# First two stages of a graph network: source indices turned earlier, gathers ahead of the K scatter, first loads of the edge stage without waits, K in five parts, no GpSimd drain at block ends

## What was changed

In the first block the transposes of the source indices move from behind all queries into the query loop, to t == 2G. The destination rows begin 18 queries late instead of 10, and the keys begin later among them. VectorE fetches the turned sources ahead of all the destination rows. GpSimd gathers four groups of Q instead of three, and all of them ahead of the K scatter, where the third group came behind it. In the edge block the loads of local ranks in the first turn no longer wait, and the copy of K is loaded in five parts of which the last comes behind the fourth (before, the fourth part held the rest). TensorE reads the bases and turns the attributes of the next group between the expansion and the scores of a group, and the first and last turn stand outside the loop. All ten blocks are opened with `no_gpsimd_drain=True`.

```diff
-AHEAD = 3
+AHEAD = 4
...
-            block = st.enter_context(nc.Block())
+            block = st.enter_context(nc.Block(no_gpsimd_drain=True))
...
-                for g in range(AHEAD - 1):
+                for g in range(AHEAD):
                     gather(g)
                 pool.wait_ge(s_pos, 1)
                 for t in range(T):
...
-                gather(AHEAD - 1)
                 pool.wait_ge(s_kst, 16 * T)
...
-                EARLY = 2 * G
+                EARLY = 3 * G + 3
                 for t in range(T):
                     query(t)
                     if t >= EARLY:
...
                         dst_row(t - EARLY)
                     if t % G == G - 1 and t // G + 2 < NG:
                         turn_normed(t // G + 2)
-                pe.wait_ge(s_srcf, 1)
-                pe.wait_ge(s_par_kept, 1)
-                for u in range(G):
-                    last = nc.tensor.transpose(psP[0:ET, u * NK:(u + 1) * NK], src_gf[:, u * ET:(u + 1) * ET], ident[0:NK, 0:NK])
-                last.then_inc(s_srcT, 1)
-                pe.wait_ge(s_q0e, T + 2)
-                for n in range(EARLY):
-                    dst_row(T - EARLY + n)
-                    if n % 2:
-                        key(n // 2)
+                    if t == 2 * G:
+                        pe.wait_ge(s_srcf, 1)
+                        pe.wait_ge(s_par_kept, 1)
+                        for u in range(G):
+                            last = nc.tensor.transpose(psP[0:ET, u * NK:(u + 1) * NK], src_gf[:, u * ET:(u + 1) * ET], ident[0:NK, 0:NK])
+                        last.then_inc(s_srcT, 1)
+                for n in range(T - EARLY, T):
+                    dst_row(n)
+                    if n % 4 == 0:
+                        if n == 2 * 4:
+                            pe.wait_ge(s_q0e, T + 2)
+                        key(n // 4 - 2)
...
-                ends(range(T - 2 * G))
                 v.wait_ge(s_srcT, 1)
                 nc.vector.tensor_copy(src_t[0:ET, 0:NK], psP[0:ET, 0:J].rearrange("p (u k) -> p k u", u=G)).then_inc(s_srck, 1)
-                ends(range(T - 2 * G, T))
+                ends(range(T))
...
-            K_GROUPS = (0, 1, 2, 3)
+            K_GROUPS = (0, 1, 2, 3, 4)
...
-                load_locals(0, 0)
                 sp.wait_ge(s_eaz, 2)
                 for g in range(1, GI):
+                    load_locals(0, g - 1, reused=False)
                     load_ea(0, g, True)
                     load_k(sp, g)
-                    load_locals(0, g)
+                load_k(sp, GI)
+                load_locals(0, GI - 1)
...
+                def groups(i, first_turn=False, last_turn=False):
+
+                    first = named_bases(i, 0)
                     for g in range(GI):
...
+                        expand(i, g, first, first_turn)
+                        if g + 1 < GI:
+                            first = named_bases(i, g + 1)
+                            turn_attributes(i, g + 1)
+                        elif not last_turn:
+                            turn_attributes(i + 1, 0)
+                        edge_scores(i, g)
+                        count_sources(i, g)
```

More of the change, by code:

```diff
@@ L678, in build @@
         s_loc = [sem1(f"locals{g}_loaded") for g in range(GI)]
-        s_kp = [sem1(f"k_parts{n}_loaded") for n in range(4)]
+        s_kp = [sem1(f"k_parts{n}_loaded") for n in range(5)]
         s_free, s_ead, s_eae, s_es, s_esk = (sem1(n) for n in ("rows_free", "ea_turned", "ea_fetched", "edge_score_done",
@@ L739, in load_ea, with load_locals @@
                         sp.sem_inc(s_ea[g], 16)
-                def load_locals(i, g):
-                    sp.wait_ge(s_kt, i * GI + g + 2)
-                    sp.wait_ge(s_kta, i * GI + g + 2)
+                def load_locals(i, g, reused=True):
+                    if reused:
+                        sp.wait_ge(s_kt, i * GI + g + 2)
+                        sp.wait_ge(s_kta, i * GI + g + 2)
                     sp.dma_start(loc[:, (g + 1) % GI, :], locals_[bass.ds((i * GI + g + 1) * G * E, G * E)]
@@ L844, in _ @@
                 pe.wait_ge(s_webd, 32)
-                with pe.Fori(0, EITER) as i:
-                    for g in range(GI):
[L847 to L884, removed]
@@ new lines, in named_bases, with turn_attributes @@
+                def named_bases(i, g):
+                    return nc.values_load_multi_w_load_instructions(
+                        base_i[0:1, bass.ds(i * GI * BW + g * BW, G)], engines=[mybir.EngineType.PE], min_val=0, max_val=KB - CB,
+                        skip_runtime_bounds_check_because="a base is a rank below N_NODES, rounded down to its row of R ranks")[1]
+                def turn_attributes(i, g):
+                    pe.wait_ge(s_ea[g], 48 * (i + 1))
+                    pe.wait_ge(s_eae, i * GI + previous_use(g, 2, GI) + 1 + GI)
+                    for n in range(3):
+                        w = min(128, G * ED - n * 128)
+                        last = nc.tensor.transpose(psE[0:w, g % 2, n * E:(n + 1) * E], ea[:, g, n * 128:n * 128 + w], ident[:])
+                    last.then_inc(s_ead, 1)
@@ new lines, in expand @@
+                def expand(i, g, first, first_turn):
+                    pe.wait_ge(s_kt, i * GI + g + 1 + GI)
+                    pe.wait_ge(s_kta, i * GI + g + 1 + GI)
+                    if first_turn:
+                        pe.wait_ge(s_kp[g], 48)
+                    elif g == 0:
+                        pe.wait_ge(s_kp[GI], 48)
+                    for m, (a, b) in enumerate(BANKS):
+                        pe.wait_ge(s_kfree, (i * GI + g) * 3 + m + 1)
+                        for u in range(a, b):
+                            for c in range(CB):
+                                last = nc.tensor.matmul(psK[:, m, (u - a) * D:(u - a + 1) * D],
+                                                        oh_k[:, K_SLOT[g], c, u * E:(u + 1) * E],
+                                                        kp[:, bass.ds(first[u] + c, 1), :].rearrange("p a d -> p (a d)"),
+                                                        start=(c == 0), stop=(c == CB - 1))
+                        last.then_inc(s_kx, 1)
@@ new lines, in edge_scores @@
+                def edge_scores(i, g):
+                    pe.wait_ge(s_eae, i * GI + g + 1 + GI)
+                    pe.wait_ge(s_esk, i * GI + previous_use(g, 2, GI) + 1 + GI)
+                    for n in range(3):
+                        w = min(128, G * ED - n * 128)
+                        last = nc.tensor.matmul(psS[:, g % 2, n * 2 * H:n * 2 * H + w // ED * H],
+                                                eaT[0:w, g, n * E:(n + 1) * E], we2[0:w, 0:w // ED * H],
+                                                start=True, stop=True)
+                    last.then_inc(s_es, 1)
@@ new lines, in count_sources @@
+                def count_sources(i, g):
+                    pe.wait_ge(s_oh, i * GI + g + 1)
+                    for u in range(G):
+                        last = nc.tensor.matmul(psC[0:P, 0:T], oh_lo[:, g, u, :], oh_hi[:, g, u, :], start=False, stop=False,
+                                                skip_group_check=True)
+                    last.then_inc(s_ohu, 1)
+                def groups(i, first_turn=False, last_turn=False):
+                    first = named_bases(i, 0)
+                    for g in range(GI):
+                        expand(i, g, first, first_turn)
[6 more added lines that the diff above has]
+                        count_sources(i, g)
@@ L885, in _ @@
+                turn_attributes(0, 0)
+                groups(0, first_turn=True)
+                with pe.Fori(1, EITER - 1) as i:
+                    groups(i)
+                groups(EITER - 1, last_turn=True)
                 nc.tensor.matmul(psC[0:P, 0:T], zb[:], zb[:, 0:T], start=False, stop=True,
```

## What the kernel has to compute

```python
x = x + L0_gnn(layernorm(x), edge_index, edge_attr_64, Wq, Wk, Wv, We, Wo, bo)
x = x + L0_ffn(layernorm(x), ...)
x = x + L1_gnn(layernorm(x), W1, W2, b, src, dst)
x = x + L1_ffn(layernorm(x), ...)

# L0_gnn
Q = (x @ Wq).reshape(N, 8, 32)
K = (x @ Wk).reshape(N, 8, 32)
V = (x @ Wv).reshape(N, 8, 32)
score = (Q[src] * K[tgt]).sum(axis=-1) * scale + edge_attr @ We
```

## The kernel as it stood

| | before |
|---|---|
| time, median of 3 runs | 2402.39 us (2397.36 to 2403.34) |
| profiled execution | 2408.03 us, span 2406.3 us |
| PE busy | 1825.5 us (76%) |
| PE weight loads busy | 1543.2 us (64%) |
| DVE busy | 1255.7 us (52%) |
| ACT busy | 903.1 us (38%) |
| POOL busy | 1182.6 us (49%) |
| L785 POOL gathers of Q in the edge block, x405 | 399.2 us, mean 986 ns |
| L867 PE expansion of K, x1680 | 289.8 us, mean 330 ns |

### One profiled run, no edit

The page is one execution under the profiler, slowest core; times in us unless marked ns, Lnnn a source line. Parts: engine busy times, 40 slices in busy tenths (PEclk is TensorE's granted clock), DMA queues, the critical chain, the costliest instruction groups (busy, mean ns, idle before and its releaser), DMA issues. The chain is left out here.

```text
span 2406.3 us, 39699 instructions
## 1 busy us (share of the span) xinstructions
PE 1825.5 (76%) x12108; PEld 1543.2 (64%) x12109; DVE 1255.7 (52%) x2596; ACT 903.1 (38%) x1905; POOL 1182.6 (49%) x1175
## 2 busy tenths in 40 slices
PE   5527978888853888699930878887858649999995
PEld 4425756666643556599930767676646649999995
DVE  6427977776757521211136877777746752222221
ACT  4325755555531443333424222222211233334341
POOL 1675777777721200244516777777750014444452
PEclk9858987877876998799965999999978669999998
DMA  4386655555562110476767766666630377777674
GB/s 119 105 178 167 168 154 154 154 151 150 149 139 68 44 43 22 129 200 193 201 156 201 232 220 231 215 225 226 215 120 0 107 230 199 196 198 193 193 195 133
DMA packets 224072, 383.39 MB, mean 159 GB/s; under 512 B 38181, under 2 KB 167748, under 8 KB 223764
## 3 DMA queue, kind: packets, MB, share of 16 engines
q1 hardware_dynamic: 158988, 243.83, 33.0%
q0 software_dynamic: 64160, 136.38, 22.7%
q10 hardware_dynamic: 840, 2.16, 0.3%
HBM read 287.62 MB, written 98.35 MB: 160 GB/s over the span
## 5 line engine op out<-in xcount | busy, mean ns | idle before, releaser
L785 POOL DMA_INDIRECT qr<-q_rows,src_t x405 | 399.2, 986 | 145.1 <-issue 120.7
L1918 POOL DMA_INDIRECT fr<-f_rows,src_i x381 | 360.4, 946 | 160.2 <-issue 111.8
L1938 PE MATMUL psP<-f_part,onehot 125*128 125x256 bf16 x2925 | 358.1, 286 | 84.0 <-DVE onehot L1964 84.0
L1938 PEld LDWEIGHTS psP<-f_part,onehot 125*128 125x128 bf16 x2925 | 297.1, 102 | 138.3 <-DVE onehot L1964 92.7
L867 PE MATMUL psK<-kp,oh_k 126*128 x1680 | 289.8, 330 | 90.3 <-DVE qr L935 52.7
L867 PEld LDWEIGHTS psK<-kp,oh_k 126*128 126x128 bf16 x1680 | 191.8, 114 | 184.8 <-issue 106.5
L1976 DVE SCALAR_TENSOR_TENSOR psA<-psA,same,fr 128x256 f32<-128x256 f32 x420 | 206.6, 492 | 93.0 <-DMA fr<-f_rows,src_i 61.6
L2046 ACT ACTIVATE acc<-psA 128x1280 f32<-128x1280 f32 x84 | 103.9, 1237 | 328.6 <-DVEq L1979 322.4
L1668 ACT ACTIVATE m1hT<-m1psH,m1par 128x128 f32<-128x128 f32 x448 | 128.1, 368 | 252.0 <-PE m1psH L1688 252.0
L1688 PEld LDWEIGHTS m1psH<-m1xT,m1w 128*128 128x128 f32 x1792 | 210.4, 193 | 2.8
L1688 PE MATMUL m1psH<-m1xT,m1w 128*128 128x128 f32 x1792 | 210.6, 276 | 0.0
(11 more groups left out here) (477 smaller groups left out, 2731.8 us busy)
## 6 DMA issues: line engine op xcount, KB each, us to landing
m1w<-in_L_ffn_W_dram SPq DMA_DIRECT2D x56, 1024.0 KB, 6.3
run_rows<-acc SPq DMA_DIRECT2D x84, 640.0 KB, 3.5
m0w<-in_L_ffn_Wd_dram SPq DMA_DIRECT2D x32, 1024.0 KB, 5.4
loc<-locals_ SPq DMA_DIRECT2D x85, 157.5 KB
ea<-in_edge_attr_dram SPq DMA_DIRECT2D x84, 140.0 KB
w_all<-in_L_ffn_W_dram SPq DMA_DIRECT2D x8, 1024.0 KB
m1b<-in_L_ffn_b_dram SPq DMA_DIRECT2D x56, 128.0 KB, 3.0
qr<-q_rows,src_t POOLq DMA_INDIRECT x420
```

Of the source, the lines that this page charges most:

```text
L785: nc.gpsimd.indirect_dma_start(out=qr[:, n % GQ, u, :], out_offset=None, in_=q_rows, in_offset=bass.IndirectOffsetOnAxis(ap=src_t[:, n, u: ...
L1918: nc.gpsimd.indirect_dma_start(out=fr[:, n % GI, u, :], out_offset=None, in_=f_rows, in_offset=bass.IndirectOffsetOnAxis(ap=src_i[:, n * G ...
L1938: last = nc.tensor.matmul(psP[:, k % 2, 0:D], onehot[:, k % 2, t, :], f_part[:, c, t, :], start=(t == 0 and c == 0), stop=(t == T - 1 and ...
```

## A guess before measuring

The prediction took the edge block to be bound by GpSimd. Its terms, +1.5 us at that block's start, -2.5, -1 and -3 us inside it and -5 us for drains, sum to -10 us: 2392 us, range 2380 to 2402.

## Measured

Faster: a run takes 0.66% less time than it did.

The changed kernel takes 2386.27 us (median of 8 runs, 2383.59 to 2393.41) beside 2402.60 us for the kernel before (8 runs, 2397.36 to 2415.87). The ratio is 0.9934, with a 95% interval of 0.9914 to 0.9953: faster by 0.66%, some 16 us. That is inside the predicted range and on the predicted side.

What follows compares the result with a forecast made beforehand.

Steps and rivals of the forecast that it cites:

- The term of the drains: Ends of blocks: half a microsecond saved at each of ten boundaries, -5 us; the 4.42 us boundary holds one drain.
- the end of the edge block follows GpSimd's one long stop: Edge block: its end moves with the moment group 3 is done, 205.37 us before; GpSimd never waits again after that.
- The start of the edge block: First block's end: gathers begin 2 to 3 us earlier, but a scatter landing, some 4 us, is awaited; +1.5 us.
- ends near where it did: First block, GpSimd's work: the 2.44 us gap before the scatter goes, five gathers of about 1.25 us are added.
- The strongest way to slower: K's scatter starts after twenty gathers, ends 6 us later; loads stay saturated, drains cost nothing: 2408 us; slower had chance 0.06.
- Inside the edge block: Edge block up to group 3's end: -2.5 us from splitting K, -1 us from missing waits, about -3 us from fewer gathers.
- The two halves of the sum: Edge block: K split and missing waits, -2.5 and -1 us; five 128 KB gathers fewer on full DMA engines, about -3 us.
- -5 us for both blocks together: First and edge blocks: +1.5 us at the edge block's start, then -2.5, -1 and about -3 us inside it.

## Looking back

### Why the prediction was right, and where its sum was wrong

**The main cause.** The gain is the drain of GpSimd at the ends of blocks. With the drains alone taken out of the kernel before, the time is 2383.66 us beside 2400.13 us, ratio 0.992; with the drains put back into the changed kernel it is 2401.36 us, ratio 1.0006. The 16 us hang on that one flag, and the rewritten first and edge blocks together add nothing to it that can be measured. That the forecast of 2392 us (-10 us) came near 2386.27 us is in part luck: two of its terms were off in opposite directions.

**The term of the drains was a third of its size.** The forecast gave half a microsecond to each of ten boundaries, 5 us; measured were 16 us. It took the boundaries as alike, and looked at one only. A drain costs where GpSimd's last work is what ends the block. Behind the two experts' blocks, where the last accumulating scatter must land, the way from its issue to the next block fell from 7.19 to 2.55 us and from 8.65 to 2.58 us, 10.7 us together; without the drain in those two places alone the time fell from 2403.61 to 2390.58 us. At the end of the first block the drain held all engines until GpSimd had issued the gathers of the third group, which no other engine needs before the next block: without it, in the otherwise unchanged kernel, the edge block began at 130.83 us instead of 136.41, and 5.2 us of that reached the end of GpSimd's longest stop. This share was not isolated by a time of its own. At the third block's end the boundary shrank as well, but nothing of it is left one block on: third and fourth block together took 254.0, 254.2 and 256.6 us in the three profiles with a drain there and 253.7 to 258.4 us in the five without; why was not isolated. At the end of the second block, where GpSimd had been idle for long, there was little to win (8.20 us from the last store's issue to the next block before, 7.80 after; 7.75 us with the drains alone taken out).

**That the end of the edge block follows GpSimd's one long stop: right in kind.** This stop ends when VectorE is done with group 3, whose buffer group 11 is gathered into. GpSimd issues 365 gathers behind it without another long wait, in 471.5 us before and 466.6 us after. The forecast expected no change of this stretch, and nearly 5 us of change are there: it took 468.8 to 471.5 us in the three profiles with both blocks as before and 466.2 to 466.8 us in the three with both as changed.

**The start of the edge block: wrong, +1.5 us forecast.** It began at 141.29 us, 4.9 us later than before even without the drain. Without drains in both, the new first block costs 10.5 us of start (130.83 to 141.29); with drains in both, 8.7 us (136.41 to 145.06). The step that failed is that GpSimd's work "ends near where it did". Its last scatter ended at 136.99 us, where the last one was at 126.31 us and the last gather at 132.63 us. The gathers started 1.1 us earlier, not 2 to 3. Twenty gathers stood ahead of the first scatter instead of ten, and where it had waited 2.44 us for K, K now waited for it: it moved from 87.46 to 97.73 us. The old boundary also did not hang on the gathers in themselves: K's scatters had landed at about 130 us, and only the drain tied the block's end to the gathers behind them. The later destination rows cost too: with the scatter put between the gathers it still started only at 92.18 us, behind a wait of 10.39 us for VectorE, where the old order without drains has 87.22 us. The strongest way to slower that the prediction named, a scatter that ends 6 us later, thus came true with 10.7 us; it did not make the kernel slower, since the drains did not cost nothing, as that rival had it.

**Inside the edge block: -6.5 us forecast, -6.9 us measured.** From the block's start to the end of the stop it was 68.96 us before and 62.06 us after. The two halves of the sum are borne out in kind. With the old edge block and the new first one it is 68.0 us, so five K parts, the loads without waits and TensorE's new order are worth 5.9 us together; with the old first block and the new edge block it is 66.8 us, so 4.7 us go with the six gathers fewer that are issued beside K's loads (3 us forecast, for five). These two do not simply add (69.3, 68.0, 66.8 and 62.1 us for the four combinations without drains). All of this is from single profiles: a second one of the old pair of blocks, with their drains, has 72.3 us, and one of the new pair, with its drains, 61.9 us. The DMA engines are full there, with a share of busy time of 1.03 to 1.04. The Trainium skill's page "DMA: Bandwidth & Descriptors", in "Queues, rings and completion order", says that each DMA engine takes turns between the queues that have work for it. No row here shows the turns, but what was measured fits: when ten gathers were moved behind the scatter, the block started 5.8 us earlier and the stop still ended at 203.37 us, where it had ended at 203.35.

**So the first two blocks cancel.** Ratios to the kernel before, drains out everywhere:

| | old edge block | new edge block |
|---|---|---|
| old first block | 0.992 (0.9893 to 0.9946) | 0.9931 (0.99 to 0.9961) |
| new first block | 0.9971 (0.995 to 0.9993) | 0.9934 (0.9914 to 0.9953) |

A new first block costs some 11 us of time under the old edge block (2394.95 us beside 2383.66), and the new edge block wins 9 us of that back (2386.27 us); the new pair does not beat the old one. The forecast had -5 us for both blocks together. The total came out within its range because this term was too favourable by about 5 us and that of the drains too small by 10 us or more.

**What stays open.** Why the gathers behind the stop take 2 to 5 us less with both blocks new was not isolated. Of the 365, 11 to 13 are over 1.2 us long there, and 18 to 25 with both blocks old; with one block new the stretch takes 468.6 and 468.3 us, hardly less than the 468.8 us at the low end of the old pair. Nor was each part of the edge block's change tried by itself. With the drains in, the profile of the new pair reached its third block at 696.00 us and two of the old pair at 700.85 and 701.94 us, while the medians show no difference. And the mixed kernel with the old first block and the new edge block reached its third block at 688.28 us, 5.2 us ahead of the changed kernel, without being faster by its median: the later blocks, whose code is the same, differ between profiles (the block of the second layer's products took 159.8 to 166.9 us).

### What to carry to other kernels

Look at every block's end and ask which engine's work ends it, and whether a barrier awaits more than the data that the next block reads. If semaphores already guard the landings, a drain on top can be pure time: here it cost 4 to 6 us where GpSimd was last (4.64 and 6.07 us behind the experts, some 4 us behind K's scatters) and nothing that could be seen where GpSimd had long been idle. Count it boundary by boundary, by the distance from its last issue to the next block's first instruction. And before work is moved ahead of a scatter that a block must await, check when the scatter's data are ready: here they had been ready some 2 us after the tenth gather, and with ten more gathers and later destination rows the next block began 10.5 us later (5.8 us of it came back when the ten were put behind the scatter).

### What the runs showed of the hardware

- Behind an accumulating scatter that a semaphore awaits, a drain of GpSimd made the way from the last issue to the next block 4.6 to 6.1 us longer: 7.19 and 8.65 us with it, 2.4 to 2.7 us without it, in the six kernels that leave it out there. With it put back, it was 7.15 and 8.63 us.
- Behind 25 scatters of K, 192 KB each, the way from the last issue to the next block was 4.3 us (136.99 to 141.29) and 4.8 us (136.98 to 141.81) in two kernels without a drain and 8.3 us with one (136.80 to 145.06).
- Without the drain, the other engines cross a block's end while GpSimd is still issuing: by 1.6 us for the third group's gathers (130.83 to 132.39 us), and by 8.2 us with two groups behind the scatter (135.45 to 143.65 us).
